# Earlier loads of the first expert's rows and factor, and an earlier copy of the bias row, in the start of a fused attention and feed-forward layer

## The edit

SyncE now reads the two expert indices and loads `la_row` and both `la_raw` parts right after it issues the bias row's store; the loads of `XS` and `CT` of the second group, which stood there, are issued later: `CT` before the second group's `XL`, `XS` after wi. `lb_row` is loaded after the first mask load. On VectorE the copy of the bias row stands ahead of the gate constants.

```diff
             sp.wait_ge(bias_row_ready, 1)
             sp.dma_start(bias_scratch, bias_row[:, :]).then_inc(bias_stored, 16)
-            sp.dma_start(XS[:, 1, :, :], x_v[1]).then_inc(x_loaded[1], 16)
-            sp.dma_start(CT[:, 1, :, :], ctx_v[1]).then_inc(ctx_loaded[1], 16)
...
+            sp.wait_ge(setup_idx, 16)
+            which = [sp.value_load(idx_sb[0:1, e:e + 1], min_val=0, max_val=lora_a_t.shape[0] - 1)
+                     for e in range(TOPK)]
+            sp.wait_ge(const_ready, 8)
+            sp.dma_start(la_row[0:RANK, :], lora_a[bass.ds(which[0], 1), :, :].rearrange("e r d -> (e r) d")
+                         ).then_inc(setup_la, 16)
+            for e in range(TOPK):
+                sp.dma_start(la_raw[:, :, e, :],
+                             lora_a_t[bass.ds(which[e], 1), :, :].rearrange("e (c p) r -> p (e c) r", p=P)
+                             ).then_inc(setup_la, 16)
             sp.wait_ge(bias_stored, 16)
...
             sp.wait_ge(mask_stored, 16)
             load_mask(0, 0)
+            sp.dma_start(lb_row[0:RANK, :], lora_b_t[bass.ds(which[0], 1), :, :].rearrange("e r f -> (e r) f")
+                         ).then_inc(setup_la, 16)
+            sp.dma_start(CT[:, 1, :, :], ctx_v[1]).then_inc(ctx_loaded[1], 16)
             sp.dma_start(XL[:, 1, :, :], xt_v[1]).then_inc(xt_loaded[1], 16)
             sp.dma_start(wi_raw[:, :, :], wi_t.rearrange("(c p) f -> p c f", p=P)).then_inc(setup_wi, 16)
-            sp.wait_ge(setup_idx, 16)
-            which = [sp.value_load(idx_sb[0:1, e:e + 1], min_val=0, max_val=lora_a_t.shape[0] - 1)
-                     for e in range(TOPK)]
-            sp.wait_ge(const_ready, 8)
-            sp.dma_start(la_row[0:RANK, :], lora_a[bass.ds(which[0], 1), :, :].rearrange("e r d -> (e r) d")
-                         ).then_inc(setup_la, 16)
-            sp.dma_start(lb_row[0:RANK, :], lora_b_t[bass.ds(which[0], 1), :, :].rearrange("e r f -> (e r) f")
-                         ).then_inc(setup_la, 16)
-            for e in range(TOPK):
-                sp.dma_start(la_raw[:, :, e, :],
-                             lora_a_t[bass.ds(which[e], 1), :, :].rearrange("e (c p) r -> p (e c) r", p=P)
-                             ).then_inc(setup_la, 16)
+            sp.dma_start(XS[:, 1, :, :], x_v[1]).then_inc(x_loaded[1], 16)
...
             def prologue():
                 mask_values()
+                bias_rows()
                 gate_constants()
-                bias_rows()
                 key_weights_low()
```

## What the kernel has to compute

```python
q = (layernorm(x) @ Wq.T).reshape(B, T_q, H, D_K)
k = (ctx @ Wk.T).reshape(B, T_k, H, D_K)
v = (ctx @ Wv.T).reshape(B, T_k, H, D_K)
scores = einsum('bqhd,bkhd->bhqk', q, k) + rel_bias[:, rp_bucket][None]
attn = softmax(where(mask, scores, -1e9))
x = x + tanh(g_xattn[0]) * (einsum('bhqk,bkhd->bqhd', attn, v).reshape(B, T_q, 256) @ Wo.T)
h = layernorm(x); out = 0
for e in range(2):                       # A (16 x 256) and Bm (1024 x 16) of expert top_k_indices[e]
    inter = relu(h @ wi.T + (h @ A.T) @ Bm.T)
    out = out + top_k_values[e] * (inter @ wo.T)
x = x + tanh(g_ffn[0]) * out
```

## The kernel as it stood

| what | value |
|---|---|
| median of 3 runs | 993.94 us |
| profiled execution, its own time | 995.29 us |
| span in its profile | 993.6 us |
| TensorE matmul busy | 958.1 us (96%) |
| VectorE busy | 724.6 us (73%) |
| GpSimd busy | 567.9 us (57%) |
| ScalarE busy | 553.9 us (56%) |
| mean granted TensorE clock | 0.991 |
| chain that ended last | TensorE 85%, VectorE 6%, ScalarE 4% |

### Profiler output for the unedited kernel

One profiled execution on the slowest core, in us unless ns is written; L12 is line 12 of the kernel. 1 busy time (PEld: TensorE's weight loads), 2 busy tenths in 40 slices (PEclk: granted clock), 3 DMA queues, 4 the chain that ended last, 5 costly groups with the idle time before them and its releaser, 6 DMA issues.

```text
span 993.6 us, 27929 instructions
## 1 busy us (share of the span) xinstructions
PE 958.1 (96%) x10458; PEld 888.1 (89%) x10458; DVE 724.6 (73%) x1444; ACT 553.9 (56%) x1004; POOL 567.9 (57%) x593
## 2 busy tenths in 40 slices
PE   4989999999999999999999999999999999999998
PEld 3579999999999999999999999999999999999998
DVE  3899777777777777777777777777787777788653
ACT  2365655555655555655555655555655555655554
POOL 3566665555665555665555765555765565765434
PEclk8799999999999999999999999999999999999999
DMA  7411111101111101111101111101111101100000
GB/s 215 148 39 50 60 50 58 46 31 56 58 48 55 45 29 56 58 48 55 46 27 58 58 48 48 52 26 58 58 48 47 54 26 58 60 18 23 23 22 22
DMA packets 54704, 51.71 MB, mean 52 GB/s; under 512 B 4978, under 2 KB 54258, under 8 KB 54658
## 3 DMA queue, kind: packets, MB, share of 16 engines
q1 hardware_dynamic: 53794, 51.08, 16.6%
q10 hardware_dynamic: 864, 0.00, 0.0%
HBM read 42.63 MB, written 8.44 MB: 51 GB/s over the span
## 4 chain that ended last, share of the span: by engine, by line
PE 85%; DVE 6%; ACT 4%; issue 2%; DMA 1%; SPq 1%; POOL 0%; ACTq 0%; DVEq 0%; POOLq 0%
PE i L1754 18%; PE y L1780 18%; PE s L1669 9%; PE o L1684 6%; PE y L1580 5%; PE i L1570 4%; PE y L1570 4%; PE i L1580 4%; PE i L1768 3%; PE y L1589 3%; PE y L1725 3%; PE s L1651 2%; DVE O_lo L1092 2%; DVE Q_lo L1092 2%; ACT Q_hi L664 2%
## 5 line engine op out<-in xcount | busy, mean ns | idle before, releaser
L465 POOL TENSOR_TENSOR T<-T,top 128x512 f32<-128x512 f32 x256 | 262.7, 1042 | 311.2 <-DVE top L1076 311.0
L675 ACT ACTIVATE PT<-s 128x512 f32<-128x512 f32 x256 | 146.8, 599 | 121.5 <-PE o L1684 66.4
L472 POOL TENSOR_TENSOR H_lo<-hf,H_hi 128x512 fp32r<-128x512 f32 x128 | 164.3, 1305 | 86.3 <-ACT H_hi L731 86.1
L1067 DVE SCALAR_TENSOR_TENSOR T<-s,rstd,bias 128x512 f32<-128x512 f32 x256 | 185.4, 744 | 2.6 <-PE s L1651 1.5
L1076 DVE TENSOR_REDUCE top<-T 128x4 f32<-128x512 f32 x256 | 167.5, 673 | 1.1
L1754 PE MATMUL i<-XT_lo,wi_hi 128*128 128x256 f32 x500 | 143.2, 286 | 0.2 <-DVE hf L1149 0.2
L1780 PE MATMUL y<-wf_hi,H_lo 128*128 128x256 f32 x496 | 141.6, 285 | 0.0
L1669 PE MATMUL s<-ident,T 128*128 128x128 f32 x1024 | 138.5, 276 | 3.1 <-POOL T L465 3.1
L1754 PE MATMUL i<-XT_hi,wi_lo 128*128 128x256 f32 x500 | 139.7, 279 | 0.0
L1754 PE MATMUL i<-XT_hi,wi_hi 128*128 128x256 f32 x500 | 139.4, 279 | 0.0
L1780 PE MATMUL y<-wf_lo,H_hi 128*128 128x256 f32 x496 | 138.9, 280 | 0.0
(11 more groups left out here) (183 smaller groups left out, 2251.2 us busy)
## 6 DMA issues: line engine op xcount, KB each, us to landing
CT<-ctx_t SPq DMA_DIRECT2D x32, 256.0 KB, 2.9
XL<-x_t SPq DMA_DIRECT2D x32, 256.0 KB, 2.8
XS<-x SPq DMA_DIRECT2D x32, 256.0 KB, 3.0
X<-x SPq DMA_DIRECT2D x32, 256.0 KB, 3.5
out<-X SPq DMA_DIRECT2D x32, 256.0 KB, 2.2
MB<-mask_scratch SPq DMA_DIRECT2D x32, 128.0 KB, 3.0
bias<-bias_scratch SPq DMA_DIRECT2D x4, 256.0 KB, 4.8
wi_raw<-wi_t SPq DMA_DIRECT2D x1, 1024.0 KB, 8.9
```

The lines of the kernel that those rows point to most:

```text
L465: nc.gpsimd.tensor_tensor(T[:, b, j, :, :], T[:, b, j, :, :], top[:, b, j, :].unsqueeze(2).broadcast_to([P, 4, SEQ]), ALU.subtract).then_i ...
L472: nc.gpsimd.tensor_tensor(HS[1][:, 2 * n:2 * n + 2, :], hf[:, n % 2, :].rearrange("p (f t) -> p f t", f=2), HS[0][:, 2 * n:2 * n + 2, :].b ...
L675: act.activation(PT[:, j, :], s_bank[j][:, :], ACT.Exp).then_inc(exp_done, 1)
L1067: nc.vector.scalar_tensor_tensor(out=T[:, b, j, :, :].rearrange("p i k -> p (i k)"), in0=s_bank[j][:, :], scalar=rstd1[:, par, b:b + 1], i ...
```

## Measured

New time over old: 0.9966, so close to no change.

The kernel after takes 990.72 us, the median of 7 runs (989.81 to 991.72); the kernel before took 994.31 us in the same comparison (991.53 to 996.21, 7 runs). The ratio is 0.9966, with a 95% interval of 0.9953 to 0.9978: about 3.4 us faster. The profiled executions have spans of 993.6 and 989.0 us.

A forecast was written before the change was run, and what follows sets the result against it. TensorE waits for loads, VectorE and GpSimd at a low clock before 45 us, then bounds the steady loop. Gains of 1.4 (wait), 1.0 (wi) and 1.5 us (clock) sum to 3.9: 993.94 - 3.9 = 990.0 us, range 986.8 to 992.8.

The forecast's parts named there:

- The wait at the transposes: At the first transposes (28.97 us): with the factor loaded early, TensorE's 1.38 us wait for GpSimd's subtraction goes, worth 1.4 us.
- The wait for the mask in front of the first scores: Before wi's row means: the 2.59 us mask wait shrinks, but that only moves the idle time in front of wi.
- wi's landing: At the wait for wi, ended at 23.99 us: an earlier bias row and bias and mask loads bring it 1.0 us forward.
- bias and mask loads would start 0.9 us earlier: In the load queue: bias row copied at about 6.3 instead of 8.64 us, so these loads start perhaps 0.9 us earlier.
- The earlier rise of the clock: With no gap from 23 to 36 us, second wi row means and scores run partly at full clock, worth 1.5 us.
- The sum: Over the first 45 us: 1.4 us wait, 1.0 us wi landing and 1.5 us clock, together 3.9 us.
- What was won before 45 us did stay: After 45 us: the steady loop is bound by TensorE, so time won earlier should be kept to the end.
- The way to the other side: Factor packets and index reads delay bias and mask loads; wi 2.5 us later, clock low longer, 995.5 us; slower 0.06.

## Looking back

### Why the prediction was right

The direction, the time (990.0 us predicted, 990.72 measured) and two of the three terms of the mechanism held. The main cause is the break in TensorE's work in front of the first transposes: VectorE waited 7.78 us for the first factor, and so the transposes waited 1.38 us. The early factor loads took that break away, and without it the clock rose at 29.4 instead of 36.8 us. Of the 3.84 us won up to the second group's keys, 1.39 us are the wait itself and 2.45 us the same work at the higher clock. With a break of 0.98 us put back by GpSimd memsets, and every load left as the change has it, the kernel took 994.51 us, the time of the kernel before (994.53 us in that comparison), and its mean granted clock was 0.991 to 0.993 in all 11 runs, against 0.995 or 0.996 in all seven of the kernel after. With the break filled by unused matmuls in the kernel before, it took 991.65 us (994.46 us without).

The terms of the sum, one by one:

- The wait at the transposes, predicted 1.4 us: right. They follow the row means at once, and start at 27.58 instead of 28.97 us, 1.39 us earlier. The wait for the mask in front of the first scores shrank too (2.59 to 1.76 us), and that only lengthened the wait for wi (2.68 to 3.69 us), as the prediction said.
- wi's landing, predicted 1.0 us earlier: wrong, it was worth nothing (the wait ended at 24.06 instead of 23.99 us). The step that failed was that bias and mask loads would start 0.9 us earlier because the bias row is copied 2.36 us earlier. Its store was issued at 6.72 instead of 9.08 us, but the bias loads that wait for it were issued at 11.24 instead of 11.06 us: the store took 4.5 us to land where it had taken 2.0. It was now issued while the initial loads still kept the DMA engines full (share 0.99 from 5 to 10 us). With the factor loads put back behind wi, so that nothing stood between the store and the bias loads, these were still issued at 11.21 us; so it was the store's landing that they waited for, and not the factor loads. That the store stood behind the initial loads fits this but was not tested alone. The Trainium skill says in "DMA: Bandwidth & Descriptors", section "Queues, rings and completion order", that each DMA engine takes the descriptors of a ring in order; the 4.5 us agree with that.
- The early copy of the bias row nevertheless mattered: with it alone put back behind the gate constants the kernel took 993.40 us. The index reads and factor loads then stood openly in front of the bias loads, and wi came at 26.26 us, which cost 1.89 us of the lead at the first addition to `wi_raw` of the second half (41.88 against 39.99 us). Another 0.8 us went in the profiled run in a second fall of the clock between 50 and 60 us. Its worth was not an earlier wi but a wi that was not later.
- The earlier rise of the clock, predicted 1.5 us: right in kind, too small. From the transposes to the second group's keys TensorE needed 4.88 instead of 7.33 us, 2.45 us less. The clock rose at 29.4 instead of 36.8 us. That term was mis-sized because only part of the second row means and scores was counted at full clock, while in fact all of them ran so.
- The sum was 3.9 us. Measured were 1.39 + 2.45 us and 0.2 us further on, 4.05 us at about 40 us in the profiled runs, and 3.4 us by the ratio. One term too large (wi) and one too small (the clock) nearly cancelled, and that the sum came so close is luck.
- What was won before 45 us did stay: at the first matmul of the feed-forward layer the kernel after is still about 4 us ahead (64.9 against 69.0 us) and at the last of them 4.6 us (974.3 against 978.9). The further 0.5 us in the loop was not explained. The profiled run of the kernel before was 1.0 us above the median of its kernel (995.29 against 994.31 us), so it may be no more than that.
- The way to the other side, factor loads and index reads that hold up the bias and mask loads until wi lands 2.5 us later, at 995.5 us in all, was real in its first half. With the early factor loads alone, without the early copy and the later second-group loads, the bias loads waited behind the reads and issues on SyncE (13.59 us against 11.06), the wait for wi ended at 27.24 us, 3.2 us later, and the kernel took 995.30 us, close to that price. But it did not come about as the prediction had it: the clock did not stay low longer, it rose at 30.7 us (36.8 us in the kernel before), and at the first addition to `wi_raw` of the second half this kernel was still 1.17 us ahead of the kernel before (42.87 against 44.04 us). Its profiled run lost 1.85 us between there and the feed-forward layer, where the clock fell a second time for 6.9 us. The change as a whole avoided both.

What stays open: with the factor loads put back behind wi and the rest of the change kept, the kernel took 996.23 us, and wi came 2.1 us later than before although issued earlier: its load took 11.2 us from issue to landing, against 8.9 us. No run tells why. Nor was it tested what the later loads of XS and CT are worth alone, and what brings the second fall of the clock.

### What to carry to other kernels

A short wait of TensorE can cost more than twice its own length when it comes while the engine works at the low clock (here 3.84 us for a wait of 1.38 us): look at the granted clock of the stretches behind the wait, and price the work there at both levels. Before moving a load forward in a queue, count what its issue and its register reads push back; a piece of work moved ahead can be worth its place only because it hides such a delay. When a store is issued earlier, check what is already in its queue: its landing, not its issue, releases what waits. And when a run is there to tell one cause from another, compare it at marks along the way as well as at the end: the kernel with the factor loads alone was ahead at 43 us and behind at 70 us, for two different reasons.

### What the runs showed of the hardware that was not expected

Breaks of 0.98 and 1.38 us in TensorE's work each went with a rise of the clock at 37.6 and 36.8 us, against 29.4 us without a break and 29.9 us with the break filled. The time at the low level, added up from the stretches, is 17.1 us before (0.3 + 15 + 1.8) and 17.0 us with the break put back into the kernel after by GpSimd memsets (4.4 + 10 + 2.6), against 10.2 us after (0.8 + 5 + 4.4). For the kernel before, the 0.3 us and the first 10 of the 15 us come from these rows:

```profile
15.00:20.00 5.00, 2.41 (x25) 2.21 (x27) 2.58 (x4) 0.60 (x1) 0.65 (x1) 0.97 1.06 317
20.00:25.00 5.00, 2.32 (x29) 1.37 (x23) 0.00 (x0) 1.15 (x2) 1.26 (x1) 0.50 0.98 228
25.00:30.00 5.00, 3.62 (x10) 1.18 (x7) 4.54 (x9) 0.00 (x0) 1.04 (x1) 0.50 0.99 271
```

The Trainium skill says in "TensorE: Matmul & The Clock Gate", section "What's actually happening", that the throttled state is the default and activity releases it; these rows agree in that the clock rose in every profile while TensorE was at work. At the very start the rows do not show the low level: they read 1.00 up to 15 us, yet in the kernel before the first group's key matmuls start 0.21 us apart up to 12.78 us and 0.12 us apart from 12.95 us on.

An unbroken stretch of work did not by itself set the time of the rise here. Where no break came, TensorE had worked for 3.5 us (factor loads alone, from 27.24 us) to 5.6 us (break filled with unused matmuls, from 24.34 us) when the clock rose. In the kernel before it had worked for 7.8 us since the end of the break, and with the break put back for 8.2 us. With the factor loads put back behind wi the clock had risen at 29.6 us, before the break of 1.53 us, and fell again for 3.4 us behind it. What in the work or in the place of the break makes this difference, no run tells.

The clock can also fall a second time, between 50 and 60 us, where VectorE is full and TensorE waits for it. It did so in four of the seven profiled runs: with the gap filled and with the factor loads alone for some 7 us, with the factor loads put back and with the bias row's copy put back for 3.4 us, which cost 1.85 and about 0.8 us by the first feed-forward matmul. In the kernel after the mean clock of 0.995 or 0.996 leaves no room for it in any of the seven runs (an estimate: the first spell of 10.2 us alone makes 0.995). The two lines below are three-microsecond stretches of the kernel with the factor loads alone, the last one in front of the fall and the first one in it.

```profile
51.00:54.00 3.00, 1.32 (x32) 1.05 (x23) 2.97 (x5) 0.87 (x2) 1.75 (x2) 1.00 0.00 0
54.00:57.00 3.00, 2.75 (x34) 2.20 (x32) 2.10 (x6) 0.60 (x1) 2.92 (x3) 0.60 0.41 130
```

The kernel after was busy for the same 1.32 of 3 us from 48 to 51 us, and its clock stayed at 1.00 behind it:

```profile
48.00:51.00 3.00, 1.32 (x37) 1.05 (x26) 2.97 (x5) 0.99 (x2) 1.63 (x2) 1.00 0.00 0
51.00:54.00 3.00, 2.75 (x42) 2.34 (x40) 2.97 (x7) 0.60 (x1) 2.92 (x3) 1.00 0.39 111
```

So the same lull brings the fall in one run and not in another. In the kernel with the filled gap it came in the profiled run, and by the mean clocks probably not in the other four, which were 2.5 to 3.3 us faster. What decides it was not tested.
